# Router steps of VectorE moved to the next pair of tiles, and result scatters of GpSimd without waits for TensorE, in a transformer kernel

## The edit

In the attention stage, for the pairs of tiles 0 and 1, VectorE computes the row weights of the even tile one half step later, and those of the odd tile, the low half and the weight table in half steps 2 to 6 of the next pair. Pair 2 keeps its order. In the sparse stage, GpSimd no longer waits for TensorE's `up` and `xt` counts from pair 14 on; it still waits for the result itself (`ye`).

```diff
@@ vector() of the attention stage
-                if ago in (11, 13):
-                    r.vector_own(2 * g + (ago - 11) // 2)
-                if ago in (12, 14):
-                    r.vector_row_weights(2 * g + (ago - 12) // 2)
-                if ago == 15:
-                    r.vector_low(g)
-                if ago == 16:
-                    r.vector_weights(g)
+                if g == 2:
+                    if ago in (11, 13):
+                        r.vector_own(2 * g + (ago - 11) // 2)
+                    if ago in (12, 14):
+                        r.vector_row_weights(2 * g + (ago - 12) // 2)
+                    if ago == 15:
+                        r.vector_low(g)
+                    if ago == 16:
+                        r.vector_weights(g)
+                else:
+                    if ago == 12:
+                        r.vector_own(2 * g)
+                    if ago == 14:
+                        r.vector_row_weights(2 * g)
+                if g:
+                    if ago == 2:
+                        r.vector_own(2 * g - 1)
+                    if ago == 4:
+                        r.vector_row_weights(2 * g - 1)
+                    if ago == 5:
+                        r.vector_low(g - 1)
+                    if ago == 6:
+                        r.vector_weights(g - 1)
@@ gpsimd() of the sparse stage
             j, i = divmod(q, 3)
-            if i == 1:
-                G.wait_ge(*up.at(min(ns, 2 * j + 8)))
-            else:
-                G.wait_ge(*xt.at(min(ns, 2 * j + (11 if i == 0 else 12))))
+            if j < ns // 4:
+                if i == 1:
+                    G.wait_ge(*up.at(2 * j + 8))
+                else:
+                    G.wait_ge(*xt.at(2 * j + (11 if i == 0 else 12)))
```

## What the kernel has to compute

```python
def _L3_xattn_ref(q, kv, seg_id, ...):
    ...
    scores = jnp.where(good[:, None, :, :], scores, NEG)
    attn = jax.nn.softmax(scores, axis=-1)
    out = jnp.einsum('bhqk,bkhd->bqhd', attn, v).reshape(b, lq, H * HD)
    return out @ W_o

def _L3_ffn_ref(hidden_states, gate_w, gate_proj_w, up_proj_w, down_proj_w):
    B, S, H, I, E, K = (2, 128, 256, 96, 64, 8)
    b, s, h = hidden_states.shape
    x = hidden_states.reshape(-1, h)
    router_logits = x @ gate_w
    routing_weights, selected = jax.lax.top_k(router_logits, K)
    routing_weights = jax.nn.softmax(routing_weights, axis=-1)
    ...
    gate = jax.lax.ragged_dot(hidden_sorted, gate_proj_w, group_sizes)
    up = jax.lax.ragged_dot(hidden_sorted, up_proj_w, group_sizes)
    down = jax.lax.ragged_dot(jax.nn.silu(gate) * up, down_proj_w, group_sizes)
    ...
    out = jnp.sum(out * routing_weights[..., None], axis=1)
    return out.reshape(b, s, h)
```

## Where the time went without the edit

| what | value |
|---|---|
| time, median of 3 | 659.57 us (658.45 to 660.13) |
| profiled execution, its own time | 657.12 us |
| its span in the trace | 654.4 us, granted clock 0.988 |
| PE busy | 597.7 us (91%) |
| DVE busy | 519.9 us (79%) |
| ACT busy | 427.2 us (65%) |
| POOL busy | 364.6 us (56%) |
| chain that ended last | PE 57%, DVE 23%, POOL 9%, ACT 5%, issue 4% |

### Its profile

How to read it: one execution, slowest core, us unless ns; L and a number is a source line. 1 busy time by engine, 2 the same in 40 slices (tenths; PEclk the granted TensorE clock), 3 DMA queues, 4 the chain that set the end, 5 groups by cost and what they waited for, 6 DMA issues and landing times.

```text
span 654.4 us, 14285 instructions
## 1 busy us (share of the span) xinstructions
PE 597.7 (91%) x4996; PEld 501.6 (77%) x5000; DVE 519.9 (79%) x1534; ACT 427.2 (65%) x1150; POOL 364.6 (56%) x524
## 2 busy tenths in 40 slices
PE   3998988998899978988999999999879999999987
PEld 2986877776579954467888788767669999999964
DVE  6395489999966777968677988876988999999576
ACT  3635568948945348866776666655336999999720
POOL 6615857985610032842454388787751666777730
PEclk9999999999989999999999999989899999999999
DMA  8999221300010014006900021154546999998296
GB/s 301 337 294 300 101 58 67 131 1 2 2 51 1 2 63 179 1 1 211 363 29 2 10 75 64 68 200 140 167 150 210 301 319 318 319 319 286 86 356 256
DMA packets 47701, 100.50 MB, mean 154 GB/s; under 512 B 7390, under 2 KB 27951, under 8 KB 46246
## 3 DMA queue, kind: packets, MB, share of 16 engines
q1 hardware_dynamic: 40374, 82.33, 37.5%
q0 software_dynamic: 7248, 17.18, 7.1%
HBM read 60.04 MB, written 43.12 MB: 158 GB/s over the span
## 4 chain that ended last, share of the span: by engine, by line
PE 57%; DVE 23%; POOL 9%; ACT 5%; issue 4%; DMA 1%; DVEq 0%; POOLq 0%; ACTq 0%
PE bank L349 13%; PE bank L351 12%; PE bank L350 12%; PE bank L2650 4%; PE bank L3693 3%; PE bank L2668 2%; DVE st L382 2%; POOL hl L1238 2%; DVE sc6n L2762 2%; DVE HN L402 1%; PE bank L2658 1%; DVE pt L1451 1%; DVE nm L1459 1%; PE bank L1574 1%; POOL raw L1329 1%
## 5 line engine op out<-in xcount | busy, mean ns | idle before, releaser
L3932 POOL DMA_INDIRECT rows_out<-ye,di x87 | 91.6, 1053 | 45.7 <-issue 22.7
L3343 POOL DMA_INDIRECT slots_in<-row,si x64 | 67.6, 1056 | 20.0 <-issue 17.2
L2825 POOL TENSOR_SCALAR p6n<-p6n,ri6n 128x128 f32<-128x128 f32 x120 | 45.7, 398 | 48.3 <-DVE ri6n L2785 47.9
L2715 ACT ACTIVATE p6n<-sc6n,mn6n 128x128 f32<-128x128 f32 x128 | 50.4, 397 | 20.5 <-DVE mn6n L2762 20.5
L349 PE MATMUL bank<-x7h,w7h 128*96 128x192 f32 x232 | 62.9, 271 | 0.0
L351 PE MATMUL bank<-x7h,w7l 128*96 128x192 f32 x232 | 58.7, 253 | 0.0
L350 PE MATMUL bank<-x7l,w7h 128*96 128x192 f32 x232 | 58.4, 252 | 0.0
L349 PE MATMUL bank<-w7h,h7h 96*128 96x256 f32 x164 | 48.6, 296 | 8.4 <-DVE X L3482 5.4
L396 POOL TENSOR_TENSOR rs<-ve,neghalf 128x2 f32<-128x2 f32 x32 | 23.1, 720 | 58.8 <-DVE ve L390 58.6
L3166 DVE TENSOR_TENSOR w7l<-w7f,w7h 128x640 fp32r<-128x640 f32 x60 | 49.5, 825 | 3.3 <-ACT w7h L3161 2.0
L3161 ACT CAST w7h<-w7f 128x640 fp32r<-128x640 f32 x64 | 47.1, 739 | 0.0
(11 more groups left out here) (483 smaller groups left out, 2235.6 us busy)
## 6 DMA issues: line engine op xcount, KB each, us to landing
w7f<-in_w SPq DMA_DIRECT2D x64, 320.0 KB, 4.7
xe<-slots_in SPq DMA_DIRECT2D x29, 432.0 KB, 5.3
slots_in<-zt SPq DMA_DIRECT2D x7, 1728.0 KB, 18.9
rows_out<-zt SPq DMA_DIRECT2D x8, 1024.0 KB, 10.8
rw<-rows_out SPq DMA_DIRECT2D x3, 2048.0 KB, 10.5
w0raw<-in_w SPq DMA_DIRECT2D x3, 768.0 KB, 10.5
wo<-in_w_o SPq DMA_DIRECT2D x1, 2048.0 KB
raw<-in_w SPq DMA_DIRECT2D x2, 704.0 KB, 9.8
```

The source lines that it names most:

```text
L2715: a = A.activation(m.p6n[q % 5][:, i, :], m.sc6n[q % 3][:, i, :], ACT.Exp, bias=m.mn6n[q % 5][:, i:i + 1], scale=-1.0, accum_out=m.su6n[q ...
L2825: a = G.tensor_scalar(p, p, m.ri6n[q % 5][:, i:i + 1], 1.0, ALU.mult, ALU.mult)
L3343: G.indirect_dma_start(out=m.buf_in, out_offset=bass.IndirectOffsetOnAxis(ap=m.si7[:, t, j:j + 1], axis=0), in_=m.row7[:, t, :], in_offset ...
L3932: G.indirect_dma_start(out=m.buf_out, out_offset=bass.IndirectOffsetOnAxis(ap=m.di7[:, q:q + 1], axis=0), in_=m.ye7[q % NY][:], in_offset= ...
```

## Measured

New time over old: 1.0061, so slower.

The change makes the kernel slower: 662.25 us against 658.35 us for the kernel before (medians of ten executions each), a ratio of 1.0061 with a 95% interval of 1.0046 to 1.0076, so 3.9 us.

A forecast was written before the change was run, and what follows sets the result against it. VectorE was taken to bound the attention stage where router work is densest. From 659.57 us, less 2.8 for relief, plus 1.0 given back where work lands and 0.2 for the late scatter, came 658.0 us, range 655.3 to 660.6.

The forecast's parts named there:

- VectorE bounds the dense stretches, and relief there gains 1.4 us each: Attention stage, where router work is densest: VectorE busy 7.79 of 8 us; two stretches relieved, 2.8 us gained in all.
- GpSimd's late first scatter costs 0.2 us: Attention stage: GpSimd's first scatter waits for row weights a half step later, ahead of a normalization; 0.2 us lost.
- the moved work costs 1.0 us where it lands: Next pair of tiles: some 4 us of VectorE work per stretch lands there, nearly fitting the second time; 1.0 us lost.
- The way to slower that was named: Attention stage: GpSimd's queue holds normalizations, TensorE's transposes wait, VectorE is full; 2.2 us net loss, about 661.8; slower 0.13.
- the sparse stage's part gains nothing: Sparse stage: TensorE bounds it, so freeing GpSimd's scatters counts nothing, though scatters and the last reload of results end sooner.

## Looking back

### Why the prediction was wrong

The prediction was 658.0 us, 1.6 us faster than the 659.57 us it started from; the change measured 662.25 us against 658.35, 3.9 us slower, outside the range of 655.3 to 660.6. The main cause: GpSimd has almost no free time from its first router scatter on, the change starts that scatter 2.5 us later by delaying the row weights that it waits for, and the in-order queue then delivers normalizations and the reciprocal root of the next pair of tiles late. With 16 of the 64 router scatters left out, the same VectorE order turned from 4.2 us slower than the old one into 2.3 us faster.

**That VectorE bounds the dense stretches, and relief there gains 1.4 us each.** Right, and sized too small. The two stretches that work was moved out of shrank from 23.13 to 21.06 and from 18.48 to 16.35 us, 4.2 us in all where 2.8 were counted. The bound was taken from the fastest pair of heads in that stretch, 4.24 us, but with the work gone pairs of heads come every 4.09 us, so that one was itself still held up. Those 4.2 us were gained, and 8.4 us lost behind them.

**That GpSimd's late first scatter costs 0.2 us.** This is the step that failed. The prediction said that the row weights come a half step later and hold up a normalization which TensorE takes only three half steps later, so the delay vanishes. The edit delays them by two half steps, and the slack that counts is that of the whole queue up to the reciprocal root, not that of one operation. In the kernel before the queue had one real pause there, of 1.65 us behind the first scatter. After the change GpSimd sat idle for 3.71 us before that scatter and then worked for 13 us without a gap over 0.3 us to the end of the reciprocal root. The pause took up part of the 2.5 us: counted from the same copy the root came 0.9 us later than before, but VectorE, relieved, needed it 1.3 us sooner. So VectorE waited 3.46 us for it where it waited 1.24 before, ScalarE then 4.23 us for VectorE, and the next copy of transposed probabilities came 7.3 us after the last one. The two stretches that the work was moved into grew by 4.2 us each (18.01 to 22.20, 20.78 to 24.97). The windows of the kernel before had shown the danger: GpSimd was busy 8.71 of 10 us from 380 to 390 us and 8.65 of 10 from 420 to 430, more than VectorE, in just the stretches where its delayed list had to be caught up, and its busy time leaves out the 0.30 us of issue between two scatters. With the even tile's weights late and nothing moved into the next pair of tiles the kernel took 660.92 us, 2.4 us slower. With these weights in their old place and the rest of the move kept it took 659.36 us, only 0.9 slower and not clear of noise; the whole move, which differs from that in these half steps alone, took 662.74 (658.56 and 658.49 us for the kernel before beside them).

**That the moved work costs 1.0 us where it lands.** Too small, and by how much depends on GpSimd. The whole move loses 8.4 us behind the relieved stretches. With 16 scatters left out, and VectorE's work the same, only 1.9 us were lost there, so 6.5 of the 8.4 us go with GpSimd's load; the 1.9 us are the most that VectorE's own fullness can account for in that run. With all scatters, the move of the odd tile's work alone gained 3.4 us in the relieved stretches and lost 3.9 behind them, so it was paid back in full. GpSimd did not wait for the odd tile's later weights: their first scatter followed the arithmetic ahead of it after 0.17 us of issue both times. How much of the 3.9 us is VectorE's fullness and how much is GpSimd's, which a faster TensorE and VectorE reach sooner, was not told apart.

**The way to slower that was named** (normalizations held behind scatters that wait for the later row weights) names the right queue, at a chance of 0.13. Its price of 2.2 us was too small, 3.9 were measured; that its 661.8 us lies near the measured 662.25 is luck, since it started from 659.57 us, a median of three, and ten executions gave 658.35. TensorE did wait for a normalization as it said (0.80 us up to 388.7 us), but the larger way, through the reciprocal root that VectorE needs for the next pair of tiles, was not seen.

**That the sparse stage's part gains nothing.** Right: alone it took 658.47 us against 658.56. One detail was wrong: the scatters do not end sooner. GpSimd issues them 0.30 us apart through the second half, with and without the waits, with one longer gap that the result itself ends, and its last scatter starts 5.9 us behind the last result both times.

**Why GpSimd alone could not be seen as the bound.** With VectorE's order of before, leaving 16 scatters out gained nothing (658.77 us against 658.49). The kernel before was balanced: VectorE holds the dense stretch, and just fast enough for GpSimd to keep up behind it. Relief of one let the other bind, and a later start of the other cost at once. That is read from these runs together; no single wait shows it. Also issuing the scatters two half steps later, so that normalizations went first, only moved the loss: the attention stage, first copy to last, fell from 80.40 to 77.75 us, and VectorE then waited 4.08 us for GpSimd at its end; the kernel took 660.40 us, 1.8 us slower.

The Trainium skill, page "DMA: Bandwidth & Descriptors", section "SWDGE vs HWDGE vs iDMA", says that the descriptors of DMAs issued from GpSimd are computed by code on GpSimd's own cores. By that, each scatter should take time from GpSimd's arithmetic; the trace agrees, with about 1.0 us for a scatter and 0.30 us of issue between two of them, during which no normalization runs.

### What to carry to other kernels

Before work is moved off the engine that bounds a stretch, add up for each other engine what it does from there to its next meeting point, issue times included; the gain ends where the next of them fills, here GpSimd at 8.7 of 10 us. A producer that is delayed by a half step costs nothing only if the whole in-order list behind its consumer has slack, not just the one operation that follows. And a wait is worth removing only where it is the one that ends last: on a queue that runs back to back, none is.

### What the runs showed of the hardware

A GpSimd normalization of four 128x128 tiles took 1.42 us beside VectorE's reduction over one source (at 369.35 us in the kernel before), but 2.19 us beside VectorE's comparison and product, which read both operands from on-chip memory (kernel after, GpSimd's line and then VectorE's):

```profile
370.43 2.19 POOL L2840 TENSOR_SCALAR p6n<-p6n,ri6n 128x128 f32<-128x128 f32 x4 [2.93 <-DVE ri6n L2785]
```
```profile
370.25 0.66 DVE L3379 TENSOR_TENSOR eq<-sl,row 128x512 f32<-128x512 f32 x1
370.95 0.74 DVE L3382 TENSOR_TENSOR eq<-eq,ex 128x512 f32<-128x512 f32 x1
```

The Trainium skill, page "GPSIMD Engine Reference", section "Key points", says that GpSimd shares its interfaces to that memory with VectorE and contends with VectorE's instructions that have two inputs there. These lines agree, with 0.77 us for one such meeting. In the totals it does not matter here: all 120 normalizations together took 45.7 us before and 45.4 after.
